# Constant products on TensorE ahead of waiting steps, in a kernel of attention, experts and FFN

### What does this kernel compute?

```python
x = L0(x, ctx)                       # norm, cross attention with quantised weights
x = L1(x, ctx, mask, mask2)          # masked self attention, masked cross attention, experts:
#   sh = silu(xf @ sh_w1.T) @ sh_w2.T;  eo[e] = silu(xf @ w1[e].T) @ w2[e].T;  x += sh + sum_e gate[e] * eo[e]
x = L2(x, ctx)                       # cross attention, then gelu FFN 256 -> 1024 -> 256
x = L3(x, ctx)                       # causal self attention, cross attention, gelu FFN
# each attention:
scores = q @ k.T * scale (+ mask);  probs = softmax(scores);  x = x + (probs @ v) @ wo
```

### Which lines change?

`warm` issues products of a constant tile of ones (bfloat16, 128 x 128 by 128 x 512, start and stop set) into one PSUM bank. Their results are never read. In the two groups of layers a table says at which steps how many are issued: behind the wait for the bank that the step overwrites, and ahead of the wait for the step's input (for S in two portions, the second once q and k have been written to DRAM). To make room for this, `take` moves ahead of the input wait in every step, and the bank waits of S and T move ahead of their input waits. There are 113 such products at 20 steps of the first group (those of S counted twice) and 111 at 21 steps of the second. Twenty more stand behind the first product of the setup. In the experts 12 + 16 stand ahead of the first transposes and of the first hidden step, into bank 6, and 8 + 6 + 8 behind the last output, while VectorE makes the moments and the root for the next norm. In all there are 294.

```diff
             pe.matmul(m["psum"][:, 0, 0:4], m["onesf"][:, :], absum[:, :], start=True, stop=True)\
               .then_inc(sg["gsum_psum"], 1)
+
+            pe.wait_ge(*sg.at("gamma_set", 0))
+            for n in range(len(W_ORDER)):
+                pe.wait_ge(*sg.at("quant_diff", 0, n + 1))
+                warm(pe, m, 1, 5)
...
+WARM = {
+    "L0": """S0.0 13 Q0.1 8 S0.2 4 S0.3 4 AV2.4 5 T2.5 2 ANY0.7 2 OT0.5 2 T0.6 3 NM1.6 3 ANY0.8 8 K0.10 2 O0.7 3 S0.9 3
+            NM0.9 3 S0.11 4 AV2.11 4 BT0.11 4 OT0.11 4 O0.11 4""",
+    "L2": """XT0.0 4 V1.0 3 Q0.1 6 Q0.2 5 S0.0 3 S0.2 4 S0.3 3 T11.3 2 AV2.3 4 O0.3 3 Q0.9 4 S0.9 3 K0.11 2 XT0.12 5
+            K0.13 2 S0.12 7 T0.12 2 S0.14 5 S0.15 6 XT0.18 3 Y0.19 4""",
+}
+
+
+def warm(pe, m, bank, count):
+
+
+    ones = m["onesb"]
+    for _ in range(count):
+        pe.matmul(m["psum"][:, bank, :], ones[:, :], ones[:, :].unsqueeze(1).broadcast_to([128, 4, 128]), start=True,
+                  stop=True)
...
+            words = WARM[group[0].name].split()
+            products = dict(zip(words[::2], map(int, words[1::2])))
+
             for st, k, un in order_of(group, "pe"):
                 y, prev = un.layer, un.back(1)
                 layers_first = Unit(group, un.g - un.n)
+                fill = products.get(f"{st}{k}.{un.g}", 0)
+                if st in READ_BY:
+                    b = take(st, k, un)
+                    warm(pe, m, b, fill)
                 if st == "XT":
                     pe.wait_ge(*sg.after("xn", un))
-                    b = take(st, k, un)
...
                 elif st == "S":
 
-                    if k == 0:
-                        pe.wait_ge(*sg.after(f"q_stacked{un.par}", un))
-                        pe.wait_ge(*sg.after(f"k_stacked{un.par}", un))
                     if k >= 2:
                         pe.wait_ge(*sg.after("s_max", un, k - 1))
                     elif prev:
                         pe.wait_ge(*sg.after("s_max", prev, prev.layer.NS - 1 + k))
+                    if fill:
+                        warm(pe, m, 2 + k % 2, fill)
+                        pe.wait_ge(*sg.after(f"k_kept{un.par}", un))
+                        pe.wait_ge(*sg.after(f"q_kept{un.par}", un))
+                        warm(pe, m, 2 + k % 2, fill)
+                    if k == 0:
+                        pe.wait_ge(*sg.after(f"q_stacked{un.par}", un))
+                        pe.wait_ge(*sg.after(f"k_stacked{un.par}", un))
...
                 elif st == "T":
 
                     i, kt, quad = k // (2 * y.NK), k % (2 * y.NK) // 2, k % 2
-                    if k % (2 * y.NK) == 0:
-                        pe.wait_ge(*sg.after("nm_first", un, i + 1))
-                        pe.wait_ge(*sg.after("nm_second", un, i + 1))
                     if k >= 2:
                         pe.wait_ge(*sg.after("p_exp", un, k - 1))
                     elif prev:
                         pe.wait_ge(*sg.after("p_exp", prev, prev.layer.NT - 1 + k))
+                    warm(pe, m, k % 2, fill)
+                    if k % (2 * y.NK) == 0:
+                        pe.wait_ge(*sg.after("nm_first", un, i + 1))
+                        pe.wait_ge(*sg.after("nm_second", un, i + 1))
...
             for n in range(B):
+                warm(pe, m, 6, 3)
                 pe.wait_ge(*sg.at("f_xn", 0, n + 1))
...
-            pe.wait_ge(*sg.at("f_lo", 0))
+            for n in range(B):
+                warm(pe, m, 6, 4)
+                pe.wait_ge(*sg.at("f_lo", 0, n + 1))
             for k in range(HC):
                 hidden(0, k)
...
+            for n in range(B):
+                warm(pe, m, 6, 2)
+                pe.wait_ge(*sg.at("x_stats", 0, n + 1))
+            warm(pe, m, 6, 6)
+            for n in range(2, len(WIDE_STEPS), 3):
+                pe.wait_ge(*sg.at("root_step", 0, n))
+                warm(pe, m, 6, 2)
```

### What did one profiled run look like?

One profiled execution on the slowest core, in us unless ns is written; L12 is line 12 of the kernel. 1 busy time (PEld: TensorE's weight loads), 2 busy tenths in 40 slices (PEclk: granted clock), 3 DMA queues, 4 the chain that ended last, 5 costly groups with the idle time before them and its releaser, 6 DMA issues. The chain is left out here.

```text
span 866.2 us, 15895 instructions; the slowest of 8 cores (849.9 to 866.2 us)
## 1 busy us (share of the span) xinstructions
PE 712.8 (82%) x5746; PEld 622.2 (72%) x5746; DVE 541.9 (63%) x1571; ACT 433.8 (50%) x935; POOL 83.7 (10%) x82
## 2 busy tenths in 40 slices
PE   0549889887889849999999995787889898698786
PEld 0547678776777639998999994666668877576575
DVE  5636667565778576655557436566758547586673
ACT  3324547342455446555554444564675356365673
POOL 4420100012120000000000002200001002110010
PEclk9967979666999869999999998799989769897899
DMA  5686643348765023333442103987201536866300
GB/s 162 209 159 151 141 76 82 99 88 175 167 156 128 14 65 118 115 99 116 115 115 98 50 1 93 214 177 171 49 2 58 120 84 133 162 122 155 74 2 22
DMA packets 87149, 93.89 MB, mean 108 GB/s; under 512 B 56488, under 2 KB 81440, under 8 KB 83616
## 3 DMA queue, kind: packets, MB, share of 16 engines
q1 hardware_dynamic: 86096, 91.87, 44.8%
q10 hardware_dynamic: 976, 1.00, 0.4%
HBM read 72.50 MB, written 20.35 MB: 107 GB/s over the span
## 5 line engine op out<-in xcount | busy, mean ns | idle before, releaser
L1305 PE MATMUL psum<-kS,qS 128*112 128x376 f32 (+1 forms) x384 | 125.7, 400 | 54.7 <-DMA qS<-q_scratch 32.4
L1305 PEld LDWEIGHTS psum<-kS,qS 128*112 128x112 f32 x384 | 68.7, 211 | 80.3 <-DMA qS<-q_scratch 34.5
L1331 PE MATMUL psum<-qS,kS 128*125 128x224 f32 (+1 forms) x448 | 96.1, 317 | 9.5 <-DVE qS L1120 3.8
L1331 PEld LDWEIGHTS psum<-qS,kS 128*125 128x125 f32 (+1 forms) x448 | 76.2, 203 | 26.2 <-DVE qS L1120 8.5
L1104 DVE TENSOR_REDUCE L2mx<-psum 112x1 f32<-112x375 f32 x128 | 66.2, 542 | 39.9 <-PE psum L1305 38.4
L181 PE MATMUL psum<-MOEw2H,MOEhH 128*112 128x256 f32 x288 | 81.2, 282 | 3.8 <-DVE x_all L1567 3.8
L181 PE MATMUL psum<-MOEw2L,MOEhH 128*112 128x256 f32 x288 | 80.9, 281 | 0.0
L181 PE MATMUL psum<-MOEw2H,MOEhL 128*112 128x256 f32 x288 | 80.8, 281 | 0.0
L1000 ACT ACTIVATE L2P<-psum 125x448 f32<-125x448 f32 (+1 forms) x112 | 57.0, 544 | 35.5 <-PE psum L1331 23.4
L1471 ACT ACTIVATE MOEhf<-psum 128x448 f32<-128x448 f32 x72 | 39.9, 554 | 68.9 <-PE psum L181 65.0
L1000 ACT ACTIVATE L0P<-psum 125x448 f32<-125x448 f32 (+1 forms) x112 | 57.0, 545 | 28.1 <-PE psum L1337 20.2
(11 more groups left out here) (266 smaller groups left out, 1857.1 us busy)
## 6 DMA issues: line engine op xcount, KB each, us to landing
kS<-k_scratch SPq DMA_DIRECT2D x32, 376.0 KB, 7.3
w1f<-ffn_w_dram SPq DMA_DIRECT2D x9, 1024.0 KB, 8.4
w2f<-ffn_w_dram SPq DMA_DIRECT2D x9, 1024.0 KB, 5.4
qS<-q_scratch SPq DMA_DIRECT2D x48, 168.0 KB, 3.5
k_scratch<-L0kHL SPq DMA_DIRECT2D x32, 188.0 KB
kS<-k_scratch SPq DMA_DIRECT2D x32, 188.0 KB, 8.2
k_scratch<-L2kHL SPq DMA_DIRECT2D x32, 188.0 KB
attn_w<-attn_w_dram SPq DMA_DIRECT2D x5, 1024.0 KB, 5.2
```

The lines of the kernel that those rows point to most:

```text
L1305: ins = pe.matmul(PS[0:S, 2 + k % 2, n * y.KP:(n + 1) * y.KP], qS[:, un.par, h // 2, h % 2, :], kS[:, un.par, h // 2, 0:y.KP], start=n == ...
L1331: ins = pe.matmul(PS[0:y.KS, k % 2, 2 * S * n:2 * S * (n + 1)], kS[:, un.par, j, kt * y.KS:(kt + 1) * y.KS], qS[:, un.par, j, :, :], start ...
```

### How fast was the old version?

| | |
|---|---|
| time, median of 3 runs | 870.32 us (869.48 to 878.96) |
| profiled execution: its own time | 867.95 us |
| its span, the slowest core | 866.2 us (cores 849.9 to 866.2) |
| granted TensorE clock, mean of each core | 0.883 to 0.899; the profiled core (3) 0.884 |
| TensorE (PE) busy | 712.8 us, 82%, 5,746 products |
| VectorE (DVE) busy | 541.9 us, 63% |
| ScalarE (ACT) busy | 433.8 us, 50% |

### Faster or slower?

Faster: a run takes 0.79% less time than it did.

Over 20 runs of each the kernel took 862.82 us (857.11 to 892.62) against 870.96 us (862.77 to 892.72) before: a ratio of 0.9921, 95% interval 0.9898 to 0.9943. That is 0.8%, or 8 us between the medians, where 842 us had been forecast. A few runs of either kernel were disturbed; no ratio here uses them.

The account below looks back on a forecast made before the run. TensorE, often at half clock, was taken as the limit, with VectorE next. Of 200 us at half clock 130 turn full, saving 25 to 35 us, less 6 us overrun: net about 28 us, forecast 842 us, between 820 and 863 us.

Parts of the forecast that it names:

- A wait of two us is followed by some thirty us at the halved clock, and the products prevent this: TensorE from 154 to 188 us: clock falls to 0.50 after a wait; products needing no data should keep it up.
- 62 us of products when warm, nearly all inside 154 us of waiting: TensorE: 294 added products at about 0.21 us each, nearly all meant for waits such as 10.7 us for stacked q.
- The same work goes by in 0.81 of the time, VectorE being the next limit, which saves 25 us of 130: Two slices at clocks 0.67 and 1.00: VectorE's busy shares give 0.667 / 0.821, so 0.19 x 130 us is saved.
- The sum of it, 25 us or up to 35 us less 6 us of overrun, taken as 28 us: Whole kernel: 25 us saved, up to 35 where VectorE has slack, against 6 us; net about 28 us, 3%.
- Overrun of the products costs 6 us: At 62 places products still run when their input arrives, some 0.1 us each; part lies on the chain.
- The way to the other side, that the clock falls all the same: TensorE: products at 0.42 us delay steps; a third on the chain adds 20 us, giving 890 us; slower by over 1%: 0.06.

### Why the kernel got 0.8% faster and not 3%

The kernel went from 870.96 to 862.82 us (ratio 0.9921, 0.9898 to 0.9943). The main cause why a much faster TensorE gave so little is that TensorE does not pace the attention layers. Each sample's first scores are mostly released by the landing of q and k, which are written to DRAM and read back stacked by head, and that trip did not get shorter with the clock: from the first write of k to the first scores it takes 20.6 us before and 20.8 us after, in the mean of 24 units. TensorE's own work shrank by 40 us, and its constant products and idle time together grew by 36 us. Two cuts show it. With two of the three products of each attention projection left out, TensorE's own work fell by another 57 us and the time by 13 us only (862.82 to 849.83). With k's trip taken away for all but the first two units of each group, whose stacked k the later ones use, no work left the compute engines and the changed kernel took 810.11 us, 53 us less; the kernel before took 803.03 us, 68 us less.

The trip is not the whole account. If it alone hid the gain, the products would have paid more once it was gone, and they seem to have cost 7 us there (810.11 against 803.03). Their own time, some 70 us, weighs against the faster clock in both cases.

The prediction, step by step:

- **A wait of two us is followed by some thirty us at the halved clock, and the products prevent this.** Right in kind, not in size. The mean clock rose from 0.889 to 0.946. But the thirty us were one of the longest stretches: a core has 24 stretches at the halved clock before, with a median of 6.8 us, and some 14 after. Together they covered 190 us of a core before and 92 after (means of the cores), so 98 us turned to full clock, where 130 us had been forecast. The products did not prevent every fall.
- **62 us of products when warm, nearly all inside 154 us of waiting.** The size was about right: they added 73 us of TensorE's time. But idle time shrank by only 37 us, from 143 to 107 us. The step looked at the waits as holes of fixed size, and they are not: as TensorE's own work shrank by 40 us, it arrived earlier at waits that ended when the transfer had landed. Before the first scores of the 24 units, 28.6 us of products took away 13 us of idle time. Products and idleness together rose by 36 us, and that swallowed nearly all of the 40 us of work.
- **The same work goes by in 0.81 of the time, VectorE being the next limit, which saves 25 us of 130.** This is the step that failed. It compared two slices with different work and took VectorE for the next limit, when the profile already named another: the longest wait of all was that of the scores for the stacked q, 32.4 us, and DMA and its queue were in the chain that ended last. What the runs show in its place is that work saved on TensorE came back mostly as waiting: 57 us less work by leaving out products of projections gave 13 us, 0.23 us for each. The clock saved 40 us of work and, with the products' own time set against it, the kernel gained 8 us; the mean span of the cores fell by only 4 us.
- **The sum of it, 25 us or up to 35 us less 6 us of overrun, taken as 28 us.** The terms as stated give 19 us with the 25 and 29 us with the upper figure of 35; the forecast of 842 us rests on the upper one. From 25 us it would have been 851 us, still 12 us too low. That 862.82 us lies just inside the stated range of 820 to 863 us is no support for the step above.
- **Overrun of the products costs 6 us.** Not found in this kernel, and not excluded: without the 63 products behind which no idle time was left it took 861.86 us (0.9887, 0.9848 to 0.9926), no shown difference, but the clock was lower too, 0.930 for 0.946, and the two may have cancelled. Found where the waits are gone: without k's trip the kernel with the products took 810.11 us (ratio to the unchanged kernel 0.9302, 0.9223 to 0.938) and that without them 803.03 us (0.922, 0.9187 to 0.9253). The intervals overlap a little, so the 7 us are likely rather than certain. There TensorE's own work was 29 us shorter with them and its idle time 30 us, and 70 us of products outweighed both.
- **The way to the other side, that the clock falls all the same.** It fell more seldom, and no loss of this kind came; where the products seem to have been a loss, in the kernel without the trip, the clock was 0.978, so it was their own time and not the clock.

The order of the waits had no part in it: with the waits moved and no product issued the kernel took 870.37 us (0.9997, 0.9962 to 1.0032).

Left open: which part of the trip paces (writes, reads, the queue's issues, the traffic, or the reads' wait for the transposed scores of the unit two earlier, which is TensorE's own work), where the 8 us arise (with products only in the second group and behind the experts' last output the kernel took 867.3 us, 0.9952, 0.9924 to 0.9981, which overlaps the whole change), and what paces the layers once the trip is gone.

The Trainium skill says in Perfetto Trace Analysis, § Optimization Strategies, that when the matmul engine sits idle waiting for others, the engines that block the critical path are the ones to improve. This case agrees: 53 us for the trip and 8 us for the clock.

### What carries over to other kernels?

Before a gain in an engine's rate is priced, look at what releases it at its longest waits. If that is a transfer that does not get shorter with this engine, most of the work saved comes back as a longer wait, as here; the exchange rate is measured by cutting a known amount of its work and reading the time (here 57 us for 13 us). Constant products that hold up the clock are cheap only as long as the wait in which they stand lasts, so they have to be counted anew when that wait is removed: the same 294 gained 0.8% with it and seem to have lost 0.9% without it.

### What did the runs show of the hardware?

Products ahead of a wait moved the fall of the clock, and did not prevent it where the wait outlasted them. The first scores of the kernel before had waited 10.70 us. In the kernel after 26 products stand there, and 6.88 us of idleness are left behind them (timeline of TensorE, then stretches of 3 us with its busy time, clock, DMA share and GB/s):

```profile
48.63 5.78 PE L674 MATMUL psum<-onesb 128*128 128x512 bf16 x26
61.29 0.97 PE L1330 MATMUL psum<-kS,qS 128*112 128x376 f32 x2 [6.88 <-DMA qS<-q_scratch]
```

```profile
52.00:55.00 3.00, 2.41 (x12) 1.00 1.06 159
55.00:58.00 3.00, 0.00 (x0) 0.82 1.13 158
58.00:61.00 3.00, 0.00 (x0) 0.50 0.90 173
61.00:64.00 3.00, 2.20 (x5) 0.50 0.71 200
...
70.00:73.00 3.00, 3.00 (x22) 0.91 0.99 166
```

The scores began at 0.50, as before. The 26 products ran at full clock, 0.222 us each (5.78 / 26), and so filled 5.8 of 12.7 us; at the halved clock they would have filled nearly all of it by estimate, 26 x 0.42 = 10.9 us (twice the 0.21 us of 256 columns at 0.50 in the kernel before). A count fixed for one clock is wrong at the other. The Trainium skill gives 426.7 ns cold and 215.7 ns warm from start to start for 512 columns (TensorE: Matmul & The Clock Gate, § Wait — 56ns, not 53.3ns?); the trace agrees with the warm figure (0.216 us from start to start among these 26) and with the cold one (0.21 us for half as many columns at clock 0.50).

A change that has nothing to do with TensorE also raised its clock: with k's trip cut, the kernel without any constant product went from 0.889 to 0.934, its idle time from 143 to 112 us, and its own work from 709.5 to 675.0 us. In this kernel the clock is lost behind waits, and shortening the waits gives part of it back without products.
